# Modulation products of a four-layer conditioned transformer: from one row block to four column groups of TensorE

### What is the reference?

```python
# layer 0: two vectors
emb_out = silu(emb) @ emb_W + emb_b;  scale, shift = split(emb_out, 2)
h = layer_norm(y, sn_g, sn_b) * (1.0 + scale) + shift
x = x + gate_msa * (silu(h) @ out_W + out_b)
# layer 1 (layer 2 likewise, its norm with gain and bias): six vectors
c6 = silu(c) @ Wc + bc
sh_msa, sc_msa, g_msa, sh_mlp, sc_mlp, g_mlp = split(c6, 6)
x = x + g_msa * (attention(_ln(x) * (1.0 + sc_msa) + sh_msa) @ Wo + bo)
x = x + g_mlp * (gelu((_ln(x) * (1.0 + sc_mlp) + sh_mlp) @ W1 + b1) @ W2 + b2)
# layer 3: two vectors per half
emb = act_quant(c) @ weight_quant(w).T + b;  scale, shift = split(emb, 2)
xn = rmsnorm(x, g) * (1 + scale) + shift
```

### What was edited?

- The E products of a step are cut by columns into four groups of 64 columns of every vector. Group g writes partitions 32g to 32g+7 (the stationary is widened from 8 to 32 columns, the rest zero), so one product becomes four with a quarter of the columns each.
- `mod_rows`, the parameters and the scratch of the fold stand on 128 partitions with 64 elements for a vector, not on 8 with 256. Parameters come by four loads instead of one, cond also as four cut loads (`cond_cut`), behind a GpSimd clear of the targets; `cond_rows` is repeated over the partitions.
- The vectors are stored by SyncE, in four stores per half layer, behind a semaphore that the fold sets; before, GpSimd issued one.
- `TURNS_TAKEN` is another merge of the same steps.

```diff
-TURNS_TAKEN = ("0002110101200001012001120110110002101111000121100101020102101010001121020101101211011212110210211011001120111022010201"
...
+TURNS_TAKEN = ("0001210201011010122021011212010211011102100010110001110210101001121010111000210001102101010210021110211101122000102012"
...
+GROUPS = P // ROWS
+CUT = D // GROUPS
...
-        mod_rows = sb("mod_rows", [BATCH, 2, 4, D])
+        mod_rows = sb("mod_rows", [P, 2, 4, CUT])
...
+                def store_mods(l, h):
+
+                    sp.wait_ge(mods_folded, 2 * l + h)
+                    c = (2 * l + h) * MODS
+                    dst = mods[:, c:c + MODS].rearrange("b (v g c) -> g b v c", g=GROUPS, c=CUT)
+                    for g in range(GROUPS):
+                        sp.dma_start(dst[g], mod_rows[ROWS * g:ROWS * g + BATCH, h, :, :]).then_inc(mods_stored[l, h], 16)
...
+                def load_params(l):
+
+                    src = d[f"params{l}"].rearrange("(v g c) -> g v c", g=GROUPS, c=CUT)
+                    for g in range(GROUPS):
+                        ins = sp.dma_start(params[l][ROWS * g:ROWS * g + BATCH, :, :], src[g].unsqueeze(0).to_broadcast([BATCH, PARAM_VECS[l], CUT]))
+                        ins.then_inc(params_loaded[l], 16)
...
-                sp.dma_start(cond_rows[:, :], d["cond"]).then_inc(cond_loaded, 16)
+                sp.dma_start(cond_rows[:, :], d["cond"].unsqueeze(0).to_broadcast([P // BATCH, BATCH, D])).then_inc(cond_loaded, 16)
+                sp.wait_ge(cuts_cleared, 1)
+                for g in range(GROUPS):
+                    sp.dma_start(cond_cut[ROWS * g:ROWS * g + BATCH, :], d["cond"][:, CUT * g:CUT * g + CUT]).then_inc(cond_cut_loaded, 16)
                 sp.dma_start(cols[:, :], d["cols"]).then_inc(const_loaded, 16)
-                load_shared(flat(params[0]), "params0", PARAM_VECS[0] * D, params_loaded[0])
+                load_params(0)
...
                 for s, l, stage, i in STEPS:
+                    if stage == "E" and (l in (0, 3) or i % 2):
+                        store_mods(l, {0: 1, 3: i}.get(l, i // 2))
...
+                def grouped(o, stationary, moving):
+                    for k in range(KT):
+                        m = moving[k].rearrange("p (v g c) -> p g v c", g=GROUPS, c=CUT)
+                        for g in range(GROUPS):
+                            ins = nc.tensor.matmul(o[ROWS * g:ROWS * g + ROWS, 0:m.shape[2] * CUT], stationary[:, k, :], m[:, g, :, :], start=(k == 0), stop=(k == KT - 1),
+                                                   skip_group_check=True)
+                    return ins
...
-                            ins = dense(o[0:BATCH, 0:c.stop - c.start], [silu_t[:, k, :] for k in range(KT)], [w_mod[l][:, k, c] for k in range(KT)])
+                            ins = grouped(o, silu_t, [w_mod[l][:, k, c] for k in range(KT)])
...
-                            ins = dense(o[0:BATCH, :], [cond_q_t[:, k, :] for k in range(KT)], [w_ada[i][:, k, :] for k in range(KT)])
+                            ins = grouped(o, cond_q_t, [w_ada[i][:, k, :] for k in range(KT)])
...
                 link = chain(pool, pool_chain)
+                nc.gpsimd.memset(cond_cut[:, :], 0.0)
+                for slot in param_slots:
+                    last = nc.gpsimd.memset(slot[:, :, :], 0.0)
+                last.then_inc(cuts_cleared, 1)
...
-                    link(last)
-                    c = (2 * l + h) * MODS
-                    pool.dma_start(mods[:, c:c + MODS], r.rearrange("b s d -> b (s d)")).then_inc(mods_stored[l, h], 16)
+                    last.then_inc(mods_folded, 1)
...
-                            nc.vector.scalar_tensor_tensor(out=r[:, 0, :], in0=o[:, 0:D], scalar=1.0, in1=v[:, at, :], op0=ALU.add, op1=ALU.add)
-                            ins = nc.vector.tensor_tensor(r[:, 1, :], o[:, D:2 * D], v[:, at + 1, :], ALU.add)
+                            nc.vector.scalar_tensor_tensor(out=r[:, 0, :], in0=o[:, 0:CUT], scalar=1.0, in1=v[:, at, :], op0=ALU.add, op1=ALU.add)
+                            ins = nc.vector.tensor_tensor(r[:, 1, :], o[:, CUT:2 * CUT], v[:, at + 1, :], ALU.add)
```

More of the change, by code:

```diff
@@ L91, in prep_steps @@
     return steps
-TURNS_TAKEN = ("0002110101200001012001120110110002101111000121100101020102101010001121020101101211011212110210211011001120111022010201"
-               "0210000211012110011011101100110010102100010101021210200211111011012002011011110101010110100111000110001100001000100112"
-               "001200100110012011001101001000111000")
+TURNS_TAKEN = ("0001210201011010122021011212010211011102100010110001110210101001121010111000210001102101010210021110211101122000102012"
+               "0102200012110110100010102011010101001101101001101211110211022101210100201011110110101010110011100101011011001101001001"
+               "100022000010011011010000010001011000")
 def schedule():
@@ L210, in build @@
         abs_sum, w_step, w_scale = (sb(n, [P, len(QUANT_NAMES)]) for n in ("abs_sum", "w_step", "w_scale"))
[L213 to L218, removed]
+        cond_t, silu_t = sb("cond_t", [P, KT, BATCH]), sb("silu_t", [P, KT, ROWS])
+        cond_rows, cond_q, cond_cut = sb("cond_rows", [P, D]), sb("cond_q", [P, D]), sb("cond_cut", [P, CUT])
+        cond_q_t = sb("cond_q_t", [P, KT, ROWS], BF16)
+        cond_max, cond_scale, cond_step = (sb(n, [P, 1]) for n in ("cond_max", "cond_scale", "cond_step"))
+        ada_step = sb("ada_step", [P, 2])
+        param_slots = [sb("params0", [P, PARAM_VECS[2], CUT]), sb("params1", [P, PARAM_VECS[1], CUT])]
         params = [param_slots[l % 2][:, 0:PARAM_VECS[l], :] for l in range(LAYERS)]
-        mod_rows = sb("mod_rows", [BATCH, 2, 4, D])
-        shift_part = sb("shift_part", [BATCH, 2, D])
+        mod_rows = sb("mod_rows", [P, 2, 4, CUT])
+        shift_part = sb("shift_part", [P, 2, CUT])
         xs = [sb(f"xs{s}", [P, TT, D]) for s in R]
@@ L281, in build @@
         consts_set, v_zeroed, bk_ready = sem("consts_set"), sem("v_zeroed"), sem("bk_ready")
+        mods_folded = sem("mods_folded")
+        cuts_cleared, cond_cut_loaded = sem("cuts_cleared"), sem("cond_cut_loaded")
         cond_silu, cond_rounded = sem("cond_silu"), sem("cond_rounded")
@@ L341, in _ @@
             def _(sp):
+                def store_mods(l, h):
[4 more added lines that the diff above has]
+                        sp.dma_start(dst[g], mod_rows[ROWS * g:ROWS * g + BATCH, h, :, :]).then_inc(mods_stored[l, h], 16)
                 def load_mod(s, l, h):
-                    sp.wait_ge(mods_stored[l, h], 16)
+                    sp.wait_ge(mods_stored[l, h], 16 * GROUPS)
                     sp.dma_start(flat(mod[s][h][:, :, :]), mods_v[s, l, h].unsqueeze(0).to_broadcast([TL, GB, MODS])).then_inc(mod_loaded[h][s], 16)
@@ L373, in _ @@
                 load_att(0, 2, att_loaded[0, "v"])
-                load_shared(flat(params[1]), "params1", PARAM_VECS[1] * D, params_loaded[1])
+                load_params(1)
                 sp.dma_start(w_mod[1], d["w_mod1"]).then_inc(wmod_loaded[1], 16)
@@ L382, in _ @@
                             load_mod(s, 0, 1)
-                        load_shared(flat(params[2]), "params2", PARAM_VECS[2] * D, params_loaded[2])
+                        load_params(2)
                     elif stage == "E" and l == 1 and i == 1:
@@ L389, in _ @@
                     elif stage == "E" and l == 1 and i == 3:
-                        sp.wait_ge(mods_stored[1, 1], 16)
+                        sp.wait_ge(mods_stored[1, 1], 16 * GROUPS)
                         load_mlp(1)
@@ L407, in _ @@
                         if i == 1:
-                            sp.wait_ge(mods_stored[1, 0], 16)
-                            sp.wait_ge(mods_stored[1, 1], 16)
-                            load_shared(flat(params[l]), f"params{l}", PARAM_VECS[l] * D, params_loaded[l])
+                            sp.wait_ge(mods_stored[1, 0], 16 * GROUPS)
+                            sp.wait_ge(mods_stored[1, 1], 16 * GROUPS)
+                            load_params(l)
                     elif stage == "O" and l < 3:
@@ L420, in _ @@
                         sp.dma_start(d["out"][s][:, i], xs[s][:, i, :]).then_inc(x_stored[s], 16)
+                for stored in mods_stored.values():
+                    sp.wait_ge(stored, 16 * GROUPS)
                 for s in R:
@@ L436, in prep @@
                         for k in range(KT):
-                            ins = nc.tensor.transpose(o[:, k * BATCH:(k + 1) * BATCH], cond_q[:, k * P:(k + 1) * P], ident[0:BATCH, 0:BATCH])
+                            ins = nc.tensor.transpose(o[:, k * BATCH:(k + 1) * BATCH], cond_q[0:BATCH, k * P:(k + 1) * P], ident[0:BATCH, 0:BATCH])
                     elif stage == "E":
@@ L670, in _ @@
                             act.wait_ge(cond_loaded, 32)
-                            nc.scalar.activation(silu_t[:, :, :], cond_t[:, :, :], ACT.Silu).then_inc(cond_silu, 1)
```

(27 more changed lines are left out.)

### Where does the old version spend its time?

One profiled execution on the slowest core, in us unless ns is written; L12 is line 12 of the kernel. 1 busy time (PEld: TensorE's weight loads), 2 busy tenths in 40 slices (PEclk: granted clock), 3 DMA queues, 4 the chain that ended last, 5 costly groups with the idle time before them and its releaser, 6 DMA issues.

```text
span 276.5 us, 4521 instructions; the slowest of 8 cores (269.6 to 276.5 us)
## 1 busy us (share of the span) xinstructions
PE 227.5 (82%) x1684; PEld 173.1 (63%) x1684; DVE 180.2 (65%) x421; ACT 127.3 (46%) x236; POOL 55.5 (20%) x70
## 2 busy tenths in 40 slices
PE   2399996889799869999697997999994979683764
PEld 0275575478455558888586864888773858551443
DVE  3489876865846891175467467544668485698972
ACT  2132043148642176255486333346494564546641
POOL 4024023540022531020300024142104000242000
PEclk9999999799889999999997577999999575556879
DMA  6994448329993592050600002022001000000011
GB/s 105 272 334 183 94 85 177 125 40 235 238 303 123 190 302 84 0 207 23 229 2 0 2 5 79 5 76 76 2 1 78 0 2 2 0 0 1 0 38 40
DMA packets 6807, 25.99 MB, mean 94 GB/s; under 512 B 1185, under 2 KB 1833, under 8 KB 5482
## 3 DMA queue, kind: packets, MB, share of 16 engines
q1 hardware_dynamic: 6562, 25.47, 31.5%
q0 software_dynamic: 224, 0.23, 0.4%
HBM read 24.95 MB, written 0.75 MB: 93 GB/s over the span
## 4 chain that ended last, share of the span: by engine, by line
PE 57%; DVE 18%; issue 14%; POOL 6%; ACT 3%; DMA 1%; ACTq 0%; SPq 0%; DVEq 0%; POOLq 0%
PE bankY L428 12%; PE bankD L428 11%; PE bankS L606 8%; PE bankT L428 6%; PE bankT L571 5%; PE bankY L580 5%; PE bankS L563 4%; DVE xm L905 3%; POOL rstd L873 3%; POOL xs L881 2%; DVE probs L1109 1%; PE bankD L485 1%; DMA xs<-in_x 1%; DVE peak L1106 1%; DVE probs L1125 1%
## 5 line engine op out<-in xcount | busy, mean ns | idle before, releaser
L571 PE MATMUL bankT<-squares,probs 128*128 128x128 f32 x96 | 19.5, 342 | 5.3 <-ACT probs L758 4.2
L873 POOL TENSOR_TENSOR rstd<-var_eps,minus_half 128x2 f32<-128x2 f32 x16 | 12.4, 775 | 55.7 <-DVE var_eps L998 55.7
L881 POOL TENSOR_TENSOR xs<-xs,mod 128x512 f32<-128x512 f32 x14 | 18.7, 1334 | 23.9 <-DVE xm L905 12.1
L758 ACT ACTIVATE probs<-probs 128x512 f32<-128x512 f32 x24 | 14.9, 626 | 17.4 <-DVE probs L1109 17.2
L580 PEld LDWEIGHTS bankY<-v_heads,probs_t 128*64 128x64 f32 x384 | 16.3, 169 | 7.2 <-issue 4.9
L580 PE MATMUL bankY<-v_heads,probs_t 128*64 128x34 f32 x384 | 18.9, 254 | 1.7 <-DVE xm L1118 1.7
L571 PEld LDWEIGHTS bankT<-squares,probs 128*128 128x128 f32 x96 | 14.0, 176 | 8.3 <-issue 6.0
L428 PE MATMUL bankY<-w_att,x_t 128*128 128x256 f32 x64 | 16.6, 404 | 1.6 <-issue 1.6
L485 PE MATMUL bankD<-squares,xm 128*128 128x128 f32 x40 | 6.7, 292 | 12.3 <-DVE xm L905 5.2
L695 ACT COPY x_t<-bankD 128x512 f32<-128x512 f32 x10 | 5.9, 586 | 23.5 <-PE bankD L485 17.5
L764 ACT COPY probs_t<-bankT 128x512 f32<-128x512 f32 x24 | 13.7, 577 | 6.2 <-PE bankT L571 6.2
(11 more groups left out here) (205 smaller groups left out, 546.4 us busy)
## 6 DMA issues: line engine op xcount, KB each, us to landing
mod<-mods SPq DMA_DIRECT2D x14, 512.0 KB, 6.4
region<-in_raw SPq DMA_DIRECT2D x4, 1024.0 KB, 13.3
w<-in_w SPq DMA_DIRECT2D x2, 1024.0 KB, 12.4
mlp<-in_w SPq DMA_DIRECT2D x2, 1024.0 KB, 8.3
w_att<-in_w_att SPq DMA_DIRECT2D x6, 256.0 KB, 10.7
region<-in_w_mod SPq DMA_DIRECT2D x1, 1536.0 KB, 14.6
mlp<-in_w_mod SPq DMA_DIRECT2D x1, 1536.0 KB, 17.5
w_att<-in_w_att SPq DMA_DIRECT2D x2, 768.0 KB, 16.4
```

What stands on the lines that cost most here:

```text
L571: ins = nc.tensor.transpose(o[:, c * P:(c + 1) * P], probs[s][:, i % 2, c * P:(c + 1) * P], ident)
L758: nc.scalar.activation(probs[s][:, i % 2, :], probs[s][:, i % 2, :], ACT.Exp).then_inc(probs_ready[s], 1)
L873: nc.gpsimd.tensor_tensor(rstd[s][:, :], var_eps[s][:, :], minus_half[:, :], ALU.pow).then_inc(rstd_ready[s], 1)
L881: nc.gpsimd.tensor_tensor(xs[s][:, :, :], xs[s][:, :, :], mod[s][h][:, 3:4, :].to_broadcast([P, TT, D]), ALU.add).then_inc(bias_added[s], 1)
```

### How fast was the old version?

| | |
|---|---|
| median of 3 runs | 278.37 us (277.56 to 279.39) |
| profiled execution | 278.33 us, span of its slowest core 276.5 us |
| busy: PE, PEld, DVE, ACT, POOL | 227.5, 173.1, 180.2, 127.3, 55.5 us |
| chain that ended last | PE 57%, DVE 18%, issue 14%, POOL 6%, ACT 3%, DMA 1% |
| PE bankT L428 on that chain | 5.9% |
| store of modulation rows | 7 times 32 KB, 2.4 us to landing |
| load of `mod` | 14 times 512 KB, 6.4 us to landing |

### Did it help?

Slower: a run takes 4.4% more time than it did.

| | before | after |
|---|---|---|
| median time | 278.72 us | 292.03 us |
| runs | 277.56 to 290.38 us | 284.60 to 298.16 us |
| ratio, 95% interval | | 1.044 (1.0385 to 1.0496) |
| median span of one core | 272.5 us | 279.9 us |
| median granted clock of one core | 0.892 | 0.859 |

The kernel became slower by 13.3 us; the ratio of the two medians is 1.048, inside the interval. The last two lines are medians over all cores of all runs that list them; a core's span is the time from its first to its last instruction. The time is that of the slowest of eight cores, and that core moved by more than the median core did.

What follows compares the result with a forecast made beforehand. The prediction took TensorE, 82% busy, to carry the modulation products on the chain. From 278.4 us it took 5 for products and 2 for folds and added 2 for the start: 273.4 us, between 268.5 and 278.5.

Steps and rivals of the forecast that it cites:

- the remade merge: At the start, the new order puts the second stream's statistics ahead of VectorE's 3.83 us wait, returning part of the cost.
- 9 us of shorter products: Modulation products on TensorE, most on the chain: 1.2 us less for each of five, about 0.4 for four, 0.6 for two.
- 5 us of gain: The part of the 9 us of TensorE time expected to show at the end, since other waits step in.
- The slower end that I named: TensorE idles at the start, weights about 3.5 us later, loads and stores delay every modulation: 281.5 us; slower had 0.12.
- my 2 us for shorter folds: GpSimd folds shrink from 256 to 64 elements per partition and the store's issue leaves that engine: 2 us gained.
- my 2 us for the longer start: SyncE issues ten more loads at 0.46 us each and four slower stores, partly returned by the merge: net cost 2 us.

### Why was the prediction wrong?

The forecast was 273.4 us, 5 us faster; the kernel takes 292.0 us, 13.3 us slower.

**The products became as short as forecast.** 512 columns were to fall from 1.81 to some 0.5 or 0.6 us, in four groups at once; one such product alone took 0.64 us. A product of 512 and one of 256 columns together take 0.80 us, after 2.8 us before. The Trainium skill, "TensorEngine Tiling (Array Packing)", section Key Properties, says that tiles operate independently and can load weights and multiply in parallel; the 0.80 us agree. A fold step on GpSimd fell from 0.72 to 0.32 us, as forecast.

**The step that failed first: the remade merge was counted as a small gain.** I took the new order of steps for a help at the start and looked at no other part of it. It is the main cause. With the old merge put back the changed kernel took 283.3 us, so 8.7 of the 13.3 us are the new order's; the new order with the old products took 288.4 us, 9.5 us more than the kernel before beside it. Two parts of it are shown. In layer 3, where no modulation product is left, it puts the next stage of the stream that is ahead before the value products of the other stream. That other stream, which ends last, needs 41.5 us from one norm to the next, after 37.8 before; with only those last 84 of the 272 steps back in the old order it was 38.4 us, and the median core (the median span over all cores and runs) ended after 275.4 us in place of 279.9. At the front the new order puts three layer-1 products nearly in a row, and the third waits 2.45 us for VectorE to empty a bank, on every core. Behind that wait the granted clock stands at half for about 27 us on two cores, 17 on one and 3 on three; one of these three falls again at 43 us, and the other two cores fall only at 46 us. When the first two products were computed four times over, which fills most of that gap with useless work (0.46 us of it remained), the time fell to 285.9 us. Four of eight cores still had half clock from 40 to 50 us then, so the wait is not the only cause of it. Not all of the front is explained: with the old products, the first 188 steps of the new order alone took 285.9 us, with the kernel before at 281.1 beside it, at full clock from 30 to 45 us and with the median core only 1.0 us later. One or two cores near a clock of 0.87 set the time there, and why they do stays open.

**The step that failed second: time taken from TensorE was counted as gained or, at worst, lost to other waits.** I put 9 us of shorter products down as 5 us of gain. With products about as short (512 columns in 0.61 us, read as bfloat16) but neither the new merge nor column groups, layout or stores, the kernel before took 283.3 us, a ratio of 1.0221 (1.0107 to 1.0336): slower by 4.4 us. That is as much as everything in the change but its merge costs (283.3 us), and with the 9.5 us of the order alone it makes 13.9, near the 13.3 measured. Where a long product had lain while VectorE was the busy engine, the shortened one left TensorE waiting 1.25 us for VectorE, and the clock fell: on one core TensorE was busy 1.17 in place of 3.09 us from 72 to 76 us, and the clock of the next 4 us was 0.50 in place of 1.00. The median clock of a core fell from 0.892 to 0.861. The Trainium skill, "TensorE: Matmul & The Clock Gate", Part 1, states that the throttled clock is the default and that activity releases it; these rows agree. With the old merge and the grouped products repeated to put the work back, the mean clocks of 80 to 100 us rose from about 0.80 to 0.97 and 1.00 and the median core gained 2.8 us, but the time hardly moved (282.4 us), so part of the 4.4 us stays open.

**Part of the gain shows where the clock stays up.** With the old last 84 steps, nine cores of the changed kernel at a clock of 0.914 or more ended after 266.3 us in the median; those of the kernel before at 0.909 to 0.911 after 270.2. These 3.9 us are near the 5 that I had counted, though on chosen cores only. But the time is the slowest core's, and in the kernels with the new front the slowest core stands 7 to 13 us over the median one, with the old front 4 to 7.

**The slower end that I named was the wrong one.** I had put it on weights and stores that come late. The first product did wait for its weights on four of eight cores, 1.71 us at most. But with the old merge the changed kernel reached layer 1 1.4 us earlier than the kernel before, no step that reads the loaded modulation rows shows a wait for them, and the time was that of the kernel before with short products alone, 283.3 us both. The median cores of these two differ, 278.8 and 276.5 us, so a cost of some 2 us for groups, layout, loads and stores is not excluded. Neither my 2 us for shorter folds nor my 2 us for the longer start was measured by itself.

### What carries over to other kernels?

Look at what a shortened operation leaves behind: where TensorE only waits for another engine, long products can keep its clock up, and here the same kernel lost 4.4 us by products that became a third as long (0.61 us in place of 1.88 for 512 columns). A change that also reorders the program is two changes; time the order by itself, and read every stage of it, even those that the change doesn't touch. With one program on eight cores, compare the median core and the slowest core separately: one tells of work and waits, the other here often told of a core that had lost its clock (0.828 on the core that ended after 290.5 us, 0.878 on the one after 273.3).

### What did the runs show of the hardware?

The same wait of 2.45 us on all eight cores was followed by half clock for about 27 us on two cores, 17 on one and 3 on three. More work made a kernel faster: two products repeated three more times brought 292.0 down to 285.9 us, and the median core from 279.9 to 275.3. Four column groups at once multiplied 512 and then 256 columns in 0.80 us, where one group took 2.8.
